# Negative maxima brought into PSUM by a turned matmul and float32r matmuls over 16 rows

### Which function is being tuned?

```python
q, k, v = jnp.split(modulate(layernorm(x), sh_msa, sc_msa) @ W_qkv, 3, axis=-1)
attn = jnp.einsum('bqhd,bkhd->bhqk', q, k) * DH ** -0.5
attn = jax.nn.softmax(attn, axis=-1)          # 16 heads of 64, 1024 queries, 1024 keys
out = jnp.einsum('bhqk,bkhd->bqhd', attn, v).reshape(B, T, 1024)
```

### Which lines change?

`mx` (128 queries by 8 groups) is split into a float32r part and the float32r rest (`mxs`, 128 x 16). One matmul with `mxs` as the stationary operand and a float32r identity as the moving one turns it into 16 rows of 128 in a bank of the ring; VectorE copies these to `negrows` in SBUF. Then eight float32r matmuls with K = 16, whose stationary operand `minus` is -1 in the two rows that belong to the group and 0 elsewhere, write minus the maximum into all 128 rows of PSUM. `minus` and the float32r identity are made once by GpSimd near the start. The copy `mlb` goes.

```diff
@@ ring_uses @@
+def rows_beside(p, d):
+
+    if d == 2:
+        return p, 1
+    if d == 6 and p < PAIRS - 1:
+        return p + 1, 0
+    return None
...
             for d in range(STEP2):
+                if p == 0 and d == 0:
+                    take((b, "rows", (p, 0)), RING_MAIN)
...
                     take((b, "sum", sums_beside(p, d)), RING_MAIN, False)
+                if rows_beside(p, d):
+                    take((b, "rows", rows_beside(p, d)), RING_MAIN)
@@ gpsimd, once @@
+            R = 4 * TPC
+            g_.memset(minus_raw[0:R, :, :], 0.0).then_inc(minus_step, 1)
+            for part in range(2):
+                pool.wait_ge(minus_step, part + 1)
+                g_.affine_select(out=minus_raw[0:R, :, :], in_=minus_raw[0:R, :, :], compare_op=ALU.not_equal, fill=-1.0,
+                                 base=-2 * TPC * part, pattern=[[-1, 2 * TPC], [0, P]],
+                                 channel_multiplier=1).then_inc(minus_step, 1)
+            pool.wait_ge(minus_step, 3)
+            g_.tensor_copy(minus[0:R, :, :], minus_raw[0:R, :, :]).then_inc(minus_done, 1)
+            g_.tensor_copy(identr[:, :], ident[:, :]).then_inc(minus_done, 1)
@@ vector @@
                     v.tensor_reduce(mx[:, :], mpart[:, :, :], AX.X, ALU.max).then_inc(mx_step, 1)
-                    dve.wait_ge(mx_step, 2 * m + 1)
-                    if m > 0:
-                        dve.wait_ge(neg_full, m)
-                    v.tensor_scalar(mlb[:, :, :], mx[:, :].unsqueeze(2).to_broadcast([P, 2 * TPC, P]), -1.0, None,
-                                    ALU.mult).then_inc(mx_step, 1)
+                    dve.wait_ge(mx_step, 3 * m + 1)
+                    v.tensor_copy(mxs[:, 0, :], mx[:, :]).then_inc(mx_step, 1)
+                    dve.wait_ge(mx_step, 3 * m + 2)
+                    v.tensor_tensor(mxs[:, 1, :], mx[:, :], mxs[:, 0, :].bitcast(F32), ALU.subtract).then_inc(mx_step, 1)
+
+            def take_rows(b, p, c):
+
+                m = (b * PAIRS + p) * 2 + c
+                bank, before, _ = RING[b, "rows", (p, c)][0]
+                dve.wait_ge(ring_full[bank], before + 1)
+                if m > 0:
+                    dve.wait_ge(neg_full, m)
+                v.tensor_copy(negrows[0:4 * TPC, :], ring[bank][0:4 * TPC, 0:P]).then_inc(ring_free[bank], 1)
...
                     for d in range(STEP2):
+                        if p == 0 and d == 0:
+                            take_rows(b, p, 0)
+                        elif d > 0 and rows_beside(p, d - 1):
+                            take_rows(b, *rows_beside(p, d - 1))
                         max_unit(2 * d)
@@ tensor @@
+            def maxima_in_rows(b, p, c):
+
+                m = (b * PAIRS + p) * 2 + c
+                bank, _, before = RING[b, "rows", (p, c)][0]
+                if m == 0:
+                    pe.wait_ge(minus_done, 2)
+                pe.wait_ge(mx_step, 3 * (m + 1))
+                pe.wait_ge(ring_free[bank], before + 1)
+                mm(ring[bank][0:4 * TPC, 0:P], mxs[:, :, :].rearrange("p a t -> p (a t)"), identr[:, :],
+                   start=True, stop=True).then_inc(ring_full[bank], 1)
...
             def negative_maxima(b, p, c, to, signal=True):
 
-                pe.wait_ge(mx_step, 2 * ((b * PAIRS + p) * 2 + c + 1))
+                bank, _, before = RING[b, "rows", (p, c)][0]
+                pe.wait_ge(ring_free[bank], before + 2)
                 for h in range(2):
                     for t in range(TPC):
-                        i = mm(to[:, h, t * P:(t + 1) * P], mlb[:, h * TPC + t, :], ident[:, :], is_transpose=True,
+                        i = mm(to[:, h, t * P:(t + 1) * P], minus[0:4 * TPC, h * TPC + t, :], negrows[0:4 * TPC, :],
                                start=(t == 0), stop=(t == TPC - 1), skip_group_check=True)
...
                     for d in range(STEP2):
+                        if p == 0 and d == 0:
+                            maxima_in_rows(b, 0, 0)
                         max_unit(2 * d)
...
                         if wanted:
                             row_sums(b, *wanted)
+                        wanted = rows_beside(p, d)
+                        if wanted:
+                            maxima_in_rows(b, *wanted)
```

More of the change, by code:

```diff
@@ L217, in dit_kernel @@
         nhalf = sb("nhalf", [P, TPC])
+        identr = sb("identr", [P, P], F32R)
+        minus = sb("minus", [P, 2 * TPC, P], F32R)
+        mxs = sb("mxs", [P, 2, 2 * TPC], F32R)
+        negrows = sb("negrows", [P, P], F32R)
         small = sb("small", [P, 64])
@@ L248, in dit_kernel @@
         xTh = at("xTh", [P, KD, T], F32R, place[0])
+        minus_raw = at("minus_raw", [P, 2 * TPC, P], F32, place[0])
         acc = sb("acc", [P, NC, 2, CH])
@@ L266, in dit_kernel @@
         place[0] = k1 + 32768
-        mlb = at("mlb", [P, 2 * TPC, P], F32, place[0] + (PAIRS - 2) * 4 * T)
         mb = at("mb", [P, 2, CH], F32, place[0] + (PAIRS - 1) * 4 * T)
@@ L328, in dit_kernel @@
         mask_a, mask_b, consts = sem("mask_a"), sem("mask_b"), sem("consts")
+        minus_step, minus_done = sem("minus_step"), sem("minus_done")
         silu_done, scb_done, msa_ps, msa_step, msa_done = (
```

### What does the profiler show before the change?

How to read it: one execution, slowest core, us unless ns; L and a number is a source line. 1 busy time by engine, 2 the same in 40 slices (tenths; PEclk the granted TensorE clock), 3 DMA queues, 4 the chain that set the end, 5 groups by cost and what they waited for, 6 DMA issues and landing times. The chain is left out here.

```text
span 1121.7 us, 17680 instructions
## 1 busy us (share of the span) xinstructions
PE 1080.5 (96%) x6816; PEld 708.0 (63%) x6816; DVE 739.8 (66%) x1116; ACT 732.0 (65%) x862; POOL 669.5 (60%) x369
## 2 busy tenths in 40 slices
PE   5989999999999998999999999999999999999996
PEld 5656555656566554788786566565556565458985
DVE  4666556566656578875885656565666666777675
ACT  3076777777777778483255677777777777856343
POOL 3077697979787979001014677977979797801001
PEclk9999999999999999999999999999999999999998
DMA  6000100000000010201002010000000000020100
GB/s 165 20 1 10 39 20 9 2 10 11 10 1 11 10 48 1 86 1 48 1 1 85 10 38 11 11 10 1 20 7 4 11 1 1 1 83 3 39 1 38
DMA packets 27363, 24.62 MB, mean 22 GB/s; under 512 B 6416, under 2 KB 24720, under 8 KB 27280
## 3 DMA queue, kind: packets, MB, share of 16 engines
q1 hardware_dynamic: 27280, 23.49, 7.0%
HBM read 21.38 MB, written 2.10 MB: 21 GB/s over the span
## 5 line engine op out<-in xcount | busy, mean ns | idle before, releaser
L620 POOL TENSOR_TENSOR acc<-acc,pb 128x1024 f32<-128x1024 f32 x176 | 432.1, 2455 | 47.2 <-ACT pb L1167 27.3
L755 DVE TENSOR_REDUCE mpart<-ps 128x1 f32<-128x512 f32 x512 | 329.2, 685 | 198.6 <-PE ps L1344 197.9
L1167 ACT ACTIVATE pb<-ps 128x1024 f32<-128x1024 f32 x256 | 258.4, 1022 | 141.3 <-PE ps L1374 140.4
L1395 PE MATMUL ps<-pb,vn 128*64 128x512 f32 x1024 | 247.5, 605 | 0.9 <-ACT o_raw L1142 0.9
L1344 PE MATMUL ps<-pt 64*128 64x512 f32 x1536 | 233.5, 409 | 8.2 <-DVE mpart L755 8.2
L1128 ACT COPY ps<-mb 128x1024 f32<-128x1024 f32 x222 | 225.8, 1017 | 18.4 <-ACT pb L1167 1.1
L1344 PEld LDWEIGHTS ps<-pt 64*128 64x128 f32 x1536 | 133.6, 184 | 129.1 <-issue 93.1
L1374 PE MATMUL ps<-pt 64*128 64x512 f32 x1536 | 200.4, 391 | 3.3 <-ACT ps L1128 2.9
L1374 PEld LDWEIGHTS ps<-pt 64*128 64x128 f32 x1536 | 142.7, 184 | 46.4 <-ACT ps L1128 11.3
L503 POOL TENSOR_SCALAR veps<-mv 128x4 f32<-128x4 f32 x16 | 8.8, 549 | 214.1 <-DVE mv L685 214.0
L1395 PEld LDWEIGHTS ps<-pb,vn 128*64 128x64 f32 x1024 | 62.3, 136 | 114.3 <-issue 83.4
(11 more groups left out here) (160 smaller groups left out, 1639.1 us busy)
## 6 DMA issues: line engine op xcount, KB each, us to landing
wraw<-in_L_cond_W_qkv_dram SPq DMA_DIRECT2D x32, 128.0 KB, 2.3
xs<-in_x_dram SPq DMA_DIRECT2D x4, 512.0 KB, 4.6
wvraw<-in_L_cond_W_qkv_dram SPq DMA_DIRECT2D x16, 128.0 KB, 2.1
Wof<-in_L_cond_W_out_dram SPq DMA_DIRECT2D x2, 1024.0 KB, 5.2
W1s<-in_L_cond_W_dram SPq DMA_DIRECT2D x2, 1024.0 KB, 4.9
W2s<-in_L_cond_W_dram SPq DMA_DIRECT2D x2, 1024.0 KB, 7.2
out_dram<-xs SPq DMA_DIRECT2D x4, 512.0 KB, 2.6
Wm<-in_L_cond_W_mod_dram SPq DMA_DIRECT2D x2, 512.0 KB, 5.9
```

The source lines that it names most:

```text
L620: g_.tensor_tensor(acc[:, c, :, :], other, pb[:, s % 4, :, :], ALU.add).then_inc(presum_done, 1)
L755: v.tensor_reduce(mpart[:, h * TPC + t, kc:kc + 1], ring[bank], AX.X, ALU.max).then_inc(ring_free[bank], 1)
L1167: a.activation(pb[:, s % 4, :, :], st[s % 2], ACT.Exp, scale=DH ** -0.5).then_inc(exp_done, 1)
L1395: i = mm(o_ps[h * DH:(h + 1) * DH, :], vn[p // 2 % 2][:, t, p % 2 * P + h * DH:p % 2 * P + (h + 1) * DH], pb[:, s % 4, h, :], start=(t == ...
```

### How long did it take before?

| | us |
|---|---|
| median of 3 runs | 1126.18 (1125.71 to 1127.03) |
| the profiled execution | 1123.43 |
| its span in the trace | 1121.7 |
| TensorE busy | 1080.5 (96%) |
| VectorE busy | 739.8 (66%) |
| ScalarE busy | 732.0 (65%) |
| GpSimd busy | 669.5 (60%) |

### What was predicted before the run?

The prediction took TensorE, working in order almost without a gap, to set the end. Its terms, 2 + 5 + 4 = 11 us slower, led from 1126.2 to about 1136 us, with a range of 1122 to 1152.

### Faster or slower?

Change in run time: +2.1%.

The changed kernel takes 1149.66 us (1148.46 to 1150.55, four runs) where the kernel before takes 1126.15 us: a ratio of 1.0209, 95% interval 1.0197 to 1.0222, 23.5 us slower. The profiled execution took 1148.46 us, with a span of 1146.7 us.

The account below looks back on a forecast made before the run.

Parts of the forecast that it names:

- float32r matmuls that stream slowly: In the eight new matmuls: float32r with few columns streams slower than assumed, and the time passes 1150 us.
- TensorE sets the end: In the eight pairs of heads of each batch, TensorE works in order almost without a gap; its time adds to the end.
- VectorE's old copy was worth nothing: The removed VectorE copy lay beside TensorE's work in the pairs of heads, so dropping it gains nothing.
- The stall behind the row sums: End of step 2: next maxima unit waits about 0.5 us for the sums' bank in 12 of 16 pairs, 6 us.
- less 2 us given back: Looser pair boundaries give back, say, 2 us of the 6 us stall, leaving 4 us.
- The eight matmuls: In place of eight transposes: 112 ns each, 0.90 us against 0.85, 34 x 0.05 = about 2 us lost.
- The turned matmuls: 32 added, of 16 weights and 128 columns, between matmuls laid out otherwise: about 0.15 us each, 5 us.

### Why the prediction had the sign right and the size wrong

The forecast was 10 us slower (1136 us; its terms make 11 us, which is 1137 us), the measurement 23.5 us. The measured 1149.66 us lies inside the range, 1122 to 1152 us, by luck: its top was set for float32r matmuls that stream slowly, and their pace was 112 ns as forecast. Point by point:

- **TensorE sets the end, and VectorE's old copy was worth nothing.** No run tests the copy by itself, and no trace speaks against it. The step behind it failed: VectorE was taken as free, and so nothing was asked of the three small instructions that took the copy's place. The subtraction reads two operands in SBUF, and it was held for a median of 2.29 us until a GpSimd addition ended, against 0.17 us alone. This delays the reductions behind it, for which TensorE waits.
- **The stall behind the row sums: 6 us, less 2 us given back.** The place and the cause were right, the term was mis-sized, and the cause was one of two. Twelve units start 0.70 to 1.00 us later (0.87 to 1.17 us with the turned matmul), 9.8 us, and nothing comes back at the ends of the pairs. With small reductions of one input in place of VectorE's copy and subtraction, so that nothing is held, all twelve kept 0.87 us, now for ScalarE's copy of the row sums, and the kernel took 1.0186 times the kernel before, against 1.0209. With the turned matmul behind the next maxima unit, so that the unit gets its old bank, ten of the twelve still began 0.87 or 1.25 us late, for the held reductions, and the ratio was 1.0307. With both edits none did, and the ratio was 1.0153.
- **The eight matmuls: 2 us lost.** Mis-sized. The pace was right (112 ns forecast and measured), but they were taken to hand over to the next group as the transposes did. Up to the second matmul of the next group they take 0.20 us more, at 26 of the 34 groups: 5.3 us. With the same eight contracting over 128 rows instead of 16 it was 0.06 us more, so that 0.14 of the 0.20 us are the change in the number of rows.
- **The turned matmuls: 5 us.** Right: 0.17 us each between the matmuls where they stand, 32 x 0.17 = 5.4 us.
- **The start** was left out. In the first pair TensorE waits 1.99 us for the first copy of rows, and the granted clock was 0.5 for 6.8 us and once more for 3.4 us; these places hold 4.7 us, while the first 50 us were 2.6 us shorter. With the copy of the first 16 rows moved ahead of the modulation the wait fell to 0.52 us, the 6.8 us of half clock stayed, and the time stayed at 1.0217 times the kernel before.

The main cause of the 23.5 us: the change takes nothing off TensorE, as eight float32r matmuls with loads of 128 columns keep the pace of the transposes, and puts three things on it, of which the largest is the stall behind the row sums (9.8 us), which two causes make, each alone enough for most of it; then the turned matmuls (5.4 us) and the eight's switch (5.3 us). The two causes are VectorE's subtraction, held by GpSimd, and the bank of the row sums, wanted one unit sooner. With the stall, most of the switch and most of the first wait taken out together the kernel still took 1.0092 times the kernel before, part of it in stretches at half clock whose cause is open.

The Trainium skill, page "SBUF — State Buffer", section "SBUF: two separate sides", says that VectorE and GpSimd share a pair of ports as an exclusive lock, held for a whole instruction, and that a VectorE instruction takes part in it with two SBUF inputs or in a two-port mode. The trace agrees for the subtraction: 2.29 us for 8 elements with two SBUF inputs, ended with GpSimd's addition, and 0.17 us for the reductions with one input. The copy was held too, for up to 1.14 us; which mode it ran in no trace here shows.

The skill's page "TensorE: Matmul & The Clock Gate", section "LDWEIGHTS (loading the stationary operand)", says that a load's time goes by its columns and that 32 rows take as long as 128. The trace agrees: a load of 16 rows by 128 columns had a median of 187 ns, and with 128 rows 192 ns.

### What carries over to other kernels?

Cost a small VectorE instruction by what it shares with GpSimd, not by its elements: give it one input, or one of its two in PSUM (this kernel's subtraction of 128 x 512 elements with one operand in PSUM took its 0.69 us each of 64 times, 52 of them beside a GpSimd instruction), when GpSimd works beside it most of the time. When a new user enters a ring of banks, write down for each later user which bank it now takes and who empties that; and when two waits end within a few tenths of a microsecond of each other, take both away before judging either. A matmul with few rows need not save anything: the eight started about 112 ns apart with 16 rows as with 128, and the change in the number of rows cost 0.14 us at the next group. Read such a cost not at the next matmul alone but one further on.

### What did the runs show of the hardware that was not expected?

- A VectorE subtraction of 128 x 8 elements took 2.2 to 2.4 us in 23 of the 24 cases in which it started with or just behind a GpSimd addition, and ended 0.02 to 0.03 us behind that addition's end. The 23 started 0.006 to 0.156 us behind the addition's start. The 24th started 0.004 us behind it and took 0.17 us, as it did in the six cases in which the addition started 0.08 us after it. A VectorE copy of 128 x 8 from SBUF was held as well (0.65 us until GpSimd's subtraction ended, 1.14 us at most). The reductions with one input and 128 x 8 results that stood in their place were not: the longest of 64 took 0.173 us.
- Contracting over 128 rows, most of them zero, was faster than over 16 where the neighbour has 128 rows: 0.94 against 1.03 us for eight matmuls up to the next one, and 1.11 against 1.25 us up to the one behind it.
- The same turned matmul of 16 weight columns adds 0.17 us between the products with `pb` and a maxima unit, and 0.36 us between a maxima unit and the scores, which both have 64 rows.
- The granted clock fell to 1.2 GHz for 6.8 us at 54 to 57 us in the trace of the changed kernel and in those of all six variants, with the wait of 2 us ahead of it and with 0.52 us; in the profiled execution of the kernel before it did not. It fell once more for 3.4 or 6.8 us between 607 and 647 us in five of the variants, and not in the kernel before, the changed kernel and the one with 128 rows. The cause stays open.
